# A two-layer graph network: the order of maxima, exponentials and copies in the attention rounds

**Profiler page.** How to read it: one execution, slowest core, us unless ns; L and a number is a source line. 1 busy time by engine, 2 the same in 40 slices (tenths; PEclk the granted TensorE clock), 3 DMA queues, 4 the chain that set the end, 5 groups by cost and what they waited for, 6 DMA issues and landing times. The chain is left out here.

```text
span 591.4 us, 12647 instructions
## 1 busy us (share of the span) xinstructions
PE 538.9 (91%) x3719; PEld 436.9 (74%) x3719; DVE 451.0 (76%) x1271; ACT 448.5 (76%) x1089; POOL 323.4 (55%) x376
## 2 busy tenths in 40 slices
PE   7899997988999999999999998898999998999873
PEld 6899985655777888888777777676777666676652
DVE  3567764887877777777666886788888888888872
ACT  2677766887677667667657466999999999999992
POOL 2555541656343443242315567477777777777546
PEclk9999999999999999999999999999999999999997
DMA  7900000000000000000000000011111111111101
GB/s 208 269 2 2 1 2 0 2 0 1 1 0 1 1 2 0 1 1 0 2 1 1 0 19 24 24 37 37 36 35 35 44 44 36 35 35 37 47 19 35
DMA packets 18727, 15.91 MB, mean 27 GB/s; under 512 B 1248, under 2 KB 16000, under 8 KB 18688
## 3 DMA queue, kind: packets, MB, share of 16 engines
q1 hardware_dynamic: 18048, 15.14, 8.6%
q10 hardware_dynamic: 640, 0.28, 0.2%
HBM read 7.03 MB, written 4.19 MB: 19 GB/s over the span
## 5 line engine op out<-in xcount | busy, mean ns | idle before, releaser
L998 ACT ACTIVATE prob<-prob,neg_max 128x256 f32<-128x256 f32 x256 | 126.8, 500 | 0.7 <-DVE neg_max L1043 0.6
L500 ACT ACTIVATE gate<-bank,bias_half 128x512 f32<-128x512 f32 (+2 forms) x164 | 107.9, 673 | 11.0 <-DVE hid L621 8.2
L666 PE MATMUL bank<-h_hi,w_hi 128*128 128x512 f32 (+2 forms) x230 | 92.5, 402 | 6.8 <-ACT gate L500 4.2
L1043 DVE CUSTOM_DVE_ANT_0 prob<-bank,masked 128x256 f32<-128x256 f32 x256 | 93.7, 414 | 2.9 <-PE bank L1122 2.9
L386 POOL TENSOR_TENSOR ax_lo<-hid,ax_hi 128x512 fp32r<-128x512 f32 (+2 forms) x32 | 47.6, 1488 | 87.4 <-DVE ax_hi L625 87.4
L667 PE MATMUL bank<-h_lo,w_hi 128*128 128x512 f32 (+2 forms) x230 | 90.9, 395 | 0.0
L668 PE MATMUL bank<-h_hi,w_lo 128*128 128x512 f32 (+2 forms) x230 | 90.8, 395 | 0.0
L386 POOL TENSOR_TENSOR h_lo<-hid,h_hi 128x512 fp32r<-128x512 f32 (+2 forms) x34 | 54.0, 1588 | 62.8 <-DVE h_hi L625 62.8
L621 DVE SCALAR_TENSOR_TENSOR hid<-gate,h1b 128x512 f32<-128x512 f32 (+2 forms) x66 | 54.7, 828 | 41.4 <-ACT h1b L507 20.3
L507 ACT ACTIVATE h1b<-cell 128x512 f32<-128x512 f32 (+2 forms) x66 | 39.7, 614 | 60.2 <-DVE cell L611 47.4
L1136 PE MATMUL bank<-ident,prob 128*128 128x128 f32 x512 | 71.0, 276 | 2.0 <-DVE probT L1051 1.7
(11 more groups left out here) (131 smaller groups left out, 1280.5 us busy)
## 6 DMA issues: line engine op xcount, KB each, us to landing
adj_nat<-res SPq DMA_DIRECT2D x32, 128.0 KB, 2.0
out_dram<-result SPq DMA_DIRECT2D x32, 128.0 KB, 1.8
res<-in_x_dram SPq DMA_DIRECT2D x1, 512.0 KB, 7.0
adj_nat<-in_adj_dram SPq DMA_DIRECT2D x1, 256.0 KB, 3.3
res<-in_x_dram SPq DMA_DIRECT2D x1, 256.0 KB, 5.5
wqkv<-in_L_gnn_W_dram SPq DMA_DIRECT2D x1, 192.0 KB, 8.6
graph_rows<-in_L_gnn_Wg_dram ACTq DMA_DIRECT2D x2, 64.0 KB, 4.8
graph_rows<-in_L_gnn_bg_dram ACTq DMA_DIRECT2D x2, 64.0 KB, 5.9
```

The costliest lines, as they stand in the source:

```text
L500: act.activation(gate[:, slot, g, w], bank[:, bank_of(p, seq, slot, g), w], ACT.Tanh, bias=b, scale=1.0 if g == 2 else 0.5).then_inc(gate_ ...
L666: pe.matmul(out_ap, lhs_hi, rhs_hi, start=start, stop=False)
L998: ins = act.activation(p, p, ACT.Exp, scale=-1.0, bias=neg_max[:, slot, col:col + 1], accum_out=prob_sum[:, slot, col:col + 1])
L1043: dve.tensor_tensor_reduce(prob[:, slot, c, h, :], bank[:, h, c * T:(c + 1) * T], masked[:, c, :], 1.0, 3.0e38, ALU.add, ALU.min, neg_max[ ...
```

**Starting point.**

| what | value |
|---|---|
| time, median of 3 runs | 593.46 us (592.95 to 596.11) |
| the profiled execution | 593.18 us, span 591.4 us |
| TensorE (PE) busy | 538.9 us, 91% |
| VectorE (DVE) busy | 451.0 us, 76% |
| ScalarE (ACT) busy | 448.5 us, 76% |
| GpSimd (POOL) busy | 323.4 us, 55% |
| 456 to 492 us, busy in 36 us | PE 32.80, ACT 33.80, DVE 31.78, POOL 28.27 |

**Computes.**

```python
x = _layernorm(x + _L0_gnn_ref(x, adj, ...), axis=-1)      # graph convolutions, LSTM windows
x = _layernorm(x + _L1_gnn_ref(x, L1_gnn_W, adj), axis=-1)

def _L1_gnn_ref(h, W, adj):
    qkv = (h @ W).reshape(Bn, Nn, 3, H, HEAD_DIM).transpose(2, 0, 3, 1, 4)
    q, k, v = (qkv[0], qkv[1], qkv[2])
    mask = jnp.where(adj == 0, -jnp.inf, 0.0)
    scores = jnp.einsum('bhid,bhjd->bhij', q, k) / np.sqrt(HEAD_DIM) + mask
    attn = jax.nn.softmax(scores, axis=-1)
    out = jnp.einsum('bhij,bhjd->bhid', attn, v)
    return out.transpose(0, 2, 1, 3).reshape(Bn, Nn, OUT_DIM)
```

**Patch.** In ScalarE's round the exponential of a head is split into its two chunks (`c`), which may stand apart. The first chunk of head 1 now stands before the copy of queries and keys, its second behind it; the two chunks of head 2 stand on either side of the copy of head 3's probabilities; head 3's stand together as before. In VectorE's round the maxima of head 1 stand before the first probability copy and no longer between the two.

```diff
-                def scores_exp(r, slot, h):
+                def scores_exp(r, slot, h, c):
                     if here(r):
-                        if h == 0:
+                        if (h, c) == (0, 0):
                             wait(act, inv_made, r - 1)
-                        act.wait_ge(max_made, (r * HEADS + h + 1) * C)
-                        for c in range(C):
-                            ...
-                        ins.then_inc(exp_done, 1)
+                        if c == 0:
+                            act.wait_ge(max_made, (r * HEADS + h + 1) * C)
+                        ...
+                        if c == C - 1:
+                            ins.then_inc(exp_done, 1)
...
-                    scores_exp(r, slot, 0)
+
+                    scores_exp(r, slot, 0, 0)
+                    scores_exp(r, slot, 0, 1)
+                    scores_exp(r, slot, 1, 0)
                     if here(r + 1):
                         act.wait_ge(s_qk, r + 2)
                         wait(act, s_scores, r)
                         act.activation(qk[nxt][:], bank[:, PSUM_QKV, :], ACT.Copy).then_inc(qk_made, 1)
-                    scores_exp(r, slot, 1)
+                    scores_exp(r, slot, 1, 1)
                     probT_copy(r - 1, 2)
-                    scores_exp(r, slot, 2)
+                    scores_exp(r, slot, 2, 0)
                     probT_copy(r - 1, 3)
+                    scores_exp(r, slot, 2, 1)
                     if here(r):
                         ...
-                    scores_exp(r, slot, 3)
+                    scores_exp(r, slot, 3, 0)
+                    scores_exp(r, slot, 3, 1)
...
                     mask_and_max(r, slot, 0)
+                    mask_and_max(r, slot, 1)
                     probT_copy(r - 1, 0)
-                    mask_and_max(r, slot, 1)
                     probT_copy(r - 1, 1)
                     mask_and_max(r, slot, 2)
                     mask_and_max(r, slot, 3)
```

More of the change, by code:

```diff
@@ L988, in _ @@
             def _(act):
-                def scores_exp(r, slot, h):
+                def scores_exp(r, slot, h, c):
                     if here(r):
-                        if h == 0:
+                        if (h, c) == (0, 0):
                             wait(act, inv_made, r - 1)
-                        act.wait_ge(max_made, (r * HEADS + h + 1) * C)
-                        for c in range(C):
[L996 to L999, removed]
-                        ins.then_inc(exp_done, 1)
+                        if c == 0:
+                            act.wait_ge(max_made, (r * HEADS + h + 1) * C)
+                        col = c * HEADS + h
+                        p = prob[:, slot, c, h, :]
+                        ins = act.activation(p, p, ACT.Exp, scale=-1.0, bias=neg_max[:, slot, col:col + 1],
+                                             accum_out=prob_sum[:, slot, col:col + 1])
+                        if c == C - 1:
+                            ins.then_inc(exp_done, 1)
                 def probT_copy(n, h):
```

**Predicted.** ScalarE was taken to bound the attention rounds; filling its 0.47 us gap in 30 rounds gives 14.1 us, less about one for new waits: 593.5 - 13 = 580.5 us, 576.5 to 586 in 8 of 10 cases.

**After the run.** The edit saved 3.5% of the run time.

The kernel takes 573.11 us (572.47 to 576.25), the median of six runs, against 594.24 us of the kernel before, run beside it: the ratio is 0.9647, 95% interval 0.9627 to 0.9668, so 21 us are gained. The profiled execution has a span of 571.2 us where 591.4 were.

The account below looks back on a forecast made before the run.

Parts of the forecast that it names:

- ScalarE bounds the rounds, and a gap of 0.47 us before the key/query copy is what it loses: ScalarE, attention rounds: 0.47 us empty before the query/key copy; head 1's first exponential, 0.49 us, was to fill it.
- Head 1's maxima fit into VectorE's wait for the transposes: VectorE, each round: head 1's maxima, 0.68 us, moved into a 0.74 us wait, would end half a microsecond before ScalarE asks.
- The sum: 30 rounds at 0.47 us, less one: Attention rounds: 30 at 0.47 us give 14.1 us, less about one; 593.5 - 13 = 580.5 us.
- slack of TensorE: TensorE, before the output products: stands 0.37 us for ScalarE's last probability copy, which was to come earlier as well.
- One microsecond off for new waits: Whole kernel: about 1 us taken off the 14.1 us gain for rounds where a new wait takes part of it.
- The other side: a later probability copy holds up the transposes of heads 2 and 3, near 597 us: Transposes of heads 2 and 3: held up, ScalarE waits 0.6 us a round instead of 0.47; near 597 us; slower 0.03.

**Why the prediction was wrong.**

The direction was right and the time was not: 580.5 us with a range of 576.5 to 586 was forecast, and 573.11 measured. The main cause of the gain: in the kernel before, each round was a ring of waits through TensorE and ScalarE, 6.83 us long. It leads from one batch's output products (transposed probabilities times v) to the copy of the next batch's queries and keys, through ScalarE's exponentials to its copy of head 3's transposed probabilities, and from there to the next output products. The change takes two exponentials, 0.98 us together, out of the leg on ScalarE: head 1's first now stands before the key/query copy (the early chunk), head 2's second behind the last probability copy (the late chunk). The round falls to 6.18 us, by 0.65 and not by 0.98: that is ScalarE's own work, in which its rows show no wait any more. With head 2's second exponential put back ahead of the last probability copy the kernel took 579.71 us, so the late chunk, on top of the other two moves, brought 6.6 of the 21 us.

- *ScalarE bounds the rounds, and a gap of 0.47 us before the key/query copy is what it loses.* Half right. The gap was there and it goes. But ScalarE lost about 0.65 us in a round (6.83 against 6.18): the rest lay before the copies of the transposed outputs (`oT`) and of the transposed tokens (`yT`), for instance 0.34 us from start to start where 0.27 is needed, too little for the trace to mark. The gap was an effect of the ring rather than the cause of its length: with the late chunk alone, which puts nothing into the gap, the kernel took 584.58 us, 10 us off, and the marked wait before the copy fell from 10.4 to 7.4 us.
- *Head 1's maxima fit into VectorE's wait for the transposes.* Right, and needed. In the kernel after, the first probability copy starts right behind the maxima, 2.40 us after the output products where it was 1.91, but TensorE's idle time before its transposes fell even so, from 2.0 to 0.3 us in all. With VectorE's order undone (head 1's maxima back between the two probability copies) the kernel took 583.82 us, 10.7 more; the early chunk alone, without the late one either, made it slower than before, 598.13 us; VectorE's order alone did next to nothing, 593.60 us.
- *The sum: 30 rounds at 0.47 us, less one.* This is the step that failed. It priced the early chunk and left out the late one, though the diff moves head 2's second exponential behind the last probability copy. The prediction saw that the output products wait for that copy and called the 0.37 us before them slack of TensorE; it was a link of the ring. That the sum nearly gives the time without the late chunk, 579.71 us, is in part luck: the gap, 0.47 us, is about as long as the exponential, 0.49, that leaves the ring. The right sum is 30 x (6.83 - 6.18) = 19.5 us, and 21 were measured; behind the last key/query copy the kernel after also takes 1.6 us less to its end (23.0 against 24.6), which that sum leaves out.
- *One microsecond off for new waits.* None came: in the stretch read, ScalarE has no empty time left.
- *The other side: a later probability copy holds up the transposes of heads 2 and 3, near 597 us.* It did not happen: ScalarE's probability copies have 1.3 us of idle time ahead of them in the whole kernel. A slower order did exist in the parts, but by another wait: with the early chunk alone ScalarE waited 0.48 us in a round for head 1's maxima.

The Trainium skill, in "Perfetto Trace Analysis", section "Identifying the Most-Contended Engine", has one optimize the engine with the highest occupancy first. In the attention rounds that names ScalarE in both kernels. It reads the kernel after well (ScalarE busy 60.00 of 60 us) and the kernel before less well: there no engine was full, ScalarE had 56.70 of 60 us from 420 to 480, and what paid was shortening the path that the engines formed together.

**What to carry to other kernels.**

In a software-pipelined loop, follow one iteration from an instruction to the same instruction one iteration later, across engines: the sum of the longest such ring, and not the largest marked gap, was the length of the iteration here (6.83 us with a marked gap of 0.38), and it can fall no further than the fullest engine's work (6.18). Instructions that nobody on the ring waits for (here exponentials of a later batch) belong behind the last instruction that somebody waits for, or into a wait; price each move by whether it leaves the ring, and then look for the next longest ring. Moves that shorten different rings may have to be made together: of this change's three parts, VectorE's order alone gave next to nothing (593.60 us of 594), head 2's late exponential alone half of the gain (584.58), and head 1's early exponential alone a loss (598.13).

**What the runs showed of the hardware.**

ScalarE's rows grew longer without costing more: the mean exponential is 592 ns in the kernel after and 500 in the one before, but from start to start back-to-back ones take 0.49 us in both. The Trainium skill, in "Perfetto Trace Analysis", section "Per-instruction lifecycle: what the profiler-reported window actually captures", says that such a row runs until its writes are acknowledged and that the next instruction may begin before; the trace agrees as far as rows of 0.65 us start 0.49 us apart. Why the rows grew no run shows. So the price of an instruction on a full engine is here the distance between starts, and small waits show up only there.
